# Norm sums of the projection stage: one matmul with the ones standing still, and four transfers that turn its row into columns

**Profiler page.** One profiled execution on the slowest core, in us unless ns is written; L12 is line 12 of the kernel. 1 busy time (PEld: TensorE's weight loads), 2 busy tenths in 40 slices (PEclk: granted clock), 3 DMA queues, 4 the chain that ended last, 5 costly groups with the idle time before them and its releaser, 6 DMA issues.

```text
span 3715.5 us, 78219 instructions
## 1 busy us (share of the span) xinstructions
PE 3337.9 (90%) x28170; PEld 1842.5 (50%) x28170; DVE 2903.1 (78%) x4328; ACT 1803.0 (49%) x2451; POOL 678.1 (18%) x419
## 2 busy tenths in 40 slices
PE   5667666339999999999999999999999999999978
PEld 4445444224555555555555555555555555555545
DVE  8999998657777777777777777777777777777776
ACT  5777777444444444444444444444444444444421
POOL 3544444321111110111111101111001111111110
PEclk9887788669999999999999999999999999999985
DMA  2222222542112211211221131122212222211101
GB/s 79 86 88 83 93 81 71 187 164 70 45 45 79 66 53 45 85 53 55 78 56 45 55 85 58 45 51 90 57 45 73 56 56 57 85 45 45 34 23 68
DMA packets 86099, 254.16 MB, mean 68 GB/s; under 512 B 11504, under 2 KB 20336, under 8 KB 72752
## 3 DMA queue, kind: packets, MB, share of 16 engines
q1 hardware_dynamic: 84912, 245.32, 21.8%
q0 software_dynamic: 1152, 8.39, 0.6%
HBM read 206.50 MB, written 47.19 MB: 68 GB/s over the span
## 4 chain that ended last, share of the span: by engine, by line
PE 81%; ACT 6%; issue 5%; DVE 5%; POOL 1%; DMA 1%; DVEq 0%; SPq 0%; ACTq 0%; POOLq 0%
PE bank L801 45%; PE bank L841 18%; PE bank L816 4%; PE bank L863 3%; PE bank L391 2%; PE bank L407 2%; DVE work L344 1%; PE bank L831 1%; PE bank L850 1%; POOL work L585 1%; PE bank L1313 1%; PE bank L333 1%; ACT work L234 1%; DVE small L356 1%; ACT work L373 1%
## 5 line engine op out<-in xcount | busy, mean ns | idle before, releaser
L801 PE MATMUL bank<-work 128*128 128x512 f16 x7680 | 1713.0, 379 | 0.0
L801 PEld LDWEIGHTS bank<-work 128*128 128x128 f16 x7680 | 736.3, 98 | 860.5 <-issue 1.9
L1040 DVE SCALAR_TENSOR_TENSOR work<-bank,cw,work 128x488 f32<-128x488 f32 (+2 forms) x1152 | 843.1, 732 | 281.8 <-ACT work L926 211.3
L841 PE MATMUL bank<-work 128*128 128x512 f16 x3120 | 705.0, 379 | 0.8 <-DVE acc L1023 0.8
L926 ACT ACTIVATE work<-bank,cb,cw 128x512 f32<-128x512 f32 x384 | 297.2, 774 | 745.6 <-PE bank L801 741.5
L931 ACT ACTIVATE work<-work 128x512 f32<-128x512 f32 x384 | 242.0, 630 | 733.3 <-DVE work L1040 733.3
L1099 POOL TENSOR_TENSOR work<-work 128x1024 f32<-128x1024 f32 x65 | 153.2, 2357 | 2047.4 <-ACT work L908 2047.4
L841 PEld LDWEIGHTS bank<-work 128*128 128x128 f16 x3120 | 305.2, 98 | 325.5 <-issue 0.9
L1023 DVE SCALAR_TENSOR_TENSOR acc<-bank,work,acc 128x512 f32 x260 | 194.1, 747 | 212.7 <-PE bank L841 212.5
L1053 DVE TENSOR_TENSOR_SCAN work<-work,eye 128x512 f32<-128x512 f32 x256 | 304.3, 1210 | 0.0
L391 PE MATMUL bank<-ident,work 128*128 128x128 f32 x1024 | 178.9, 332 | 137.7 <-ACT work L373 107.7
(11 more groups left out here) (144 smaller groups left out, 3558.7 us busy)
## 6 DMA issues: line engine op xcount, KB each, us to landing
work<-xt SPq DMA_DIRECT2D x64, 1024.0 KB, 4.8
work<-da SPq DMA_DIRECT2D x128, 512.0 KB, 6.8
work<-in_w_in SPq DMA_DIRECT2D x16, 768.0 KB, 4.3
w_split<-work SPq DMA_DIRECT2D x16, 768.0 KB, 3.3
work<-w_split SPq DMA_DIRECT2D x24, 512.0 KB, 3.6
acc<-in_x SPq DMA_DIRECT2D x32, 256.0 KB, 3.7
work<-in_w_in SPq DMA_DIRECT2D x16, 512.0 KB, 3.6
w_split<-work SPq DMA_DIRECT2D x16, 512.0 KB, 2.7
```

Source lines behind the costliest of these rows:

```text
L801: mm = pe.matmul(b[:, :], w_g[:, n, w_part, k, :], xT[:, par, x_part, k, :], start=s == 0, stop=s == len(steps) - 1)
L841: mm = pe.matmul(bank[6 + q % 2][:, :], yn[:, y_part, t, q * P:(q + 1) * P], w_o[:, w_part, t, :], start=s == 0, stop=s == len(steps) - 1)
L1040: dve.scalar_tensor_tensor(out=o[:, :, s:], in0=h[:, :, 0:SEQ - s], scalar=cw[:, bass.ds(i, 1), tap], in1=o[:, :, s:], op0=ALU.mult, op1=A ...
```

**Old kernel.**

| | before |
|---|---|
| time, median of 3 (lowest to highest) | 3713.01 us (3708.98 to 3715.55) |
| profiled execution, its own time | 3717.13 us |
| its span | 3715.5 us |
| PE busy | 3337.9 us (90%) |
| DVE busy | 2903.1 us (78%) |
| ACT busy | 1803.0 us (49%) |
| POOL busy | 678.1 us (18%) |
| PE share of the chain that ended last | 81% |
| granted TensorE clock from 2000 to 2450 us | 1.00 |
| PE busy from 2000 to 2450 us | 450.00 us |

**Task.**

```python
y = jnp.moveaxis(ys, 0, 1) + x * D[None, None, :, None]
y = y.reshape(B, L, I)
yg = y.reshape(B, L, G, GROUP_SIZE)          # G = 8, GROUP_SIZE = 512
var = jnp.mean(yg * yg, axis=-1, keepdims=True)
yn = (yg * lax.rsqrt(var + EPS)).reshape(B, L, I) * norm_weight
yn = yn * jax.nn.silu(gate)
out = jnp.einsum('bli,di->bld', yn, out_proj_w)
```

**Patch.**

`norm_sums` becomes one matmul: the column of ones stands and the 512 tokens of `sq` move, and the sums come out as one row of 512 on one partition. `mean_square` works on that row. Four transfers by SyncE then write 128 numbers each, from the row to a column of `ms` (one number for each partition), and GpSimd waits for these in place of DVE. In SyncE's list they stand behind `load_da` (and behind the weights of the next group) and ahead of the load of `xT`.

```diff
         ms = view(4)
+        ms_row = view(TOK, parts=1)
...
         c_rms = signal("c_rms", 1)
+        c_row = signal("c_row", 64)
...
         def norm_sums(pe, it):
             pe.wait_ge(c_ssum.sem, c_ssum.at(it, 2))
             pe.wait_ge(c_ysc.sem, c_ysc.at(it, 1))
-            for q in range(4):
-                mm = pe.matmul(bank[5][:, q:q + 1], sq[:, q * P:(q + 1) * P], ones[:, 0:1], start=True, stop=True)
-            mm.then_inc(c_norm.sem, 1)
+            pe.matmul(bank[5][0:1, :], ones[:, 0:1], sq[:, :], start=True, stop=True).then_inc(c_norm.sem, 1)
...
         def mean_square(dve, it):
             dve.wait_ge(c_norm.sem, c_norm.at(it, 1))
-            dve.tensor_scalar(ms, bank[5][:, 0:4], 1.0 / 512, EPS, ALU.mult, ALU.add).then_inc(c_rms.sem, 1)
+            dve.wait_ge(c_row.sem, c_row.at(it - 1, 64))
+            dve.sem_inc(stand, 1)
+            dve.tensor_scalar(ms_row, bank[5][0:1, :], 1.0 / 512, EPS, ALU.mult, ALU.add).then_inc(c_rms.sem, 1)
+
+        def turn_row(sp, it):
+
+            sp.wait_ge(c_rms.sem, c_rms.at(it, 1))
+            sp.sem_inc(stand, 1)
+            sp.wait_ge(c_r.sem, c_r.at(it - 1, 1))
+            sp.sem_inc(stand, 1)
+            for q in range(4):
+                sp.dma_start(ms[:, q:q + 1], ms_row[:, q * P:(q + 1) * P]).then_inc(c_row.sem, 16)
...
-            pool.wait_ge(c_rms.sem, c_rms.at(it, 1))
+            pool.wait_ge(c_row.sem, c_row.at(it, 64))
             pool.tensor_tensor(rr, ms, half_neg[:, :], ALU.pow).then_inc(c_r.sem, 1)
...
                 load_da(sp, 0 if final else u + 1, g + 1 if final else g)
+            turn_row(sp, it)
             if not (isinstance(j, int) and j == 3 and last):
...
             c_sp(sp)
+            turn_row(sp, G * TILES)
             d_sp(sp)
```

**Estimate beforehand.** The prediction took PE to set the pace in this stage, busy without a break. Its sum was 3713 + 130 (pairs of turns) + 40 (seven group ends) = about 3885 us, range 3755 to 3965; slower 0.95.

**After the run.** Run time went up by 9.4%.

| | before | after |
|---|---|---|
| time, median | 3710.99 us | 4061.93 us |
| lowest to highest, of 4 runs each | 3707.41 to 3715.55 | 4058.15 to 4071.97 |
| ratio, 95% interval | | 1.094 [1.092, 1.097] |
| span of the profiled execution | 3715.5 us | 4058.2 us |
| PE busy | 3337.9 us (90%) | 3436.4 us (85%) |

The change costs 351 us by the medians, 342.7 us between the two profiled spans, twice the 172 us that were forecast. The range went up to 3965 us and does not hold it.

What follows compares the result with a forecast made beforehand.

Steps and rivals of the forecast that it cites:

- PE saves nothing: On PE, four small products of 0.95 us become one fp32 matmul of 512 columns, 0.92 us: no saving.
- DVE's wider pass: DVE's pass over four numbers becomes one over 512: about 0.69 instead of 0.16 us, 0.53 us more.
- The transfers are late beside da: Small transfers queue behind the da load, the power ends at 2055.5 to 2057, and row_scale waits 2 to 3.5 us.
- the seven turns that end a group: Next group's gate weights (1 MB) and da lie ahead of the row: 6 us more each, 40 us.
- what a late power costs PE: PE loses 2.5 to 4 us in one turn, 1 to 2.5 us in the other; 32 pairs: 110 to 210 us.
- The term that was too small: the waits: PE's loss over 32 pairs of turns from the late row_scale, conv(4), SiLU and turn_x(2): middle 130 us.
- The other side of the forecast: Transfers don't queue, land some 3 us after issue: 3716 us, or about 3750 with 0.53 us lost every second turn.

**Why the prediction had the direction right and the size wrong.**

**The main cause.** The inverse root of every turn now passes through four transfers of 128 numbers that run while the DMA engines load da, the 1 MB that SyncE fetches for the next turn. They land 5.7 us after their issue where the same transfers, issued ahead of that load, land after 2.0 us. The power result comes too late for `row_scale`; that holds up one convolution on DVE, its SiLU on ACT and the transposes on PE, so PE stands idle 237.8 us in 63 turns, and the output products behind the waits take 80 us more at a lower granted clock: it was 0.68 to 0.86 over the 24 matmuls behind 48 of the 63 waits, and 1.00 behind the other 15. With the transfers left out the kernel took 3744 us, with the same transfers moved ahead of the da load 3747 us, against 4062 us with the change and 3711 us before.

**PE saves nothing: right, but it isn't even.** The forecast set one product of 512 columns (0.92 us) against four small ones (0.95 us busy). The one product measured 1.02 us, and PE's loads and starts around it count too. From the transposes before the sums to the projection after them, PE took 1.25 us before (2044.30 to 2045.55) and takes 1.49 us now (2048.41 to 2049.90), 0.24 us more. In 65 turns that is 16 us, where the sum had none. With the transfers left out two turns took 42.30 and 42.77 us where they took 42.05 and 42.26 us before, and the kernel 33 us more by the medians, 24 us between the profiled spans. The starts, before and then after the change:

```profile
2044.30 0.60 PE L863 MATMUL bank<-ident,work 128*128 128x128 f32 x4
...
2045.55 5.34 PE L801 MATMUL bank<-work 128*128 128x512 f16 x24
```

```profile
2048.41 0.60 PE L863 MATMUL bank<-ident,work 128*128 128x128 f32 x4
...
2049.90 5.35 PE L803 MATMUL bank<-work 128*128 128x512 f16 x24
```

**DVE's wider pass: right in size, half of it on the path.** Forecast were 0.53 us more in every second turn; the pass took 0.68 against 0.16 us, but of the 0.51 us by which the longer of two turns grew when the transfers were left out, 0.24 are PE's, so 0.27 us of DVE's reached the path.

**The transfers are late beside da: right in time, but not for their place in the queue.** The forecast had the power end 9 to 10.6 us after the start of da's issue and `row_scale` wait 2 to 3.5 us. In the turn shown the power ends 10.3 us after it (2049.45 to 2059.77) and `row_scale` waits 2.65 us. The forecast had them queue behind da. With the transfers on GpSimd's own queue they landed after 5.9 us and the kernel still took 4002 us, and with a single transfer in place of four it took 4008 us. With one queue or two, the last of the four landed 0.66 us (median) after the second of da's two transfers in an ordinary turn. So the order in SyncE's queue (60 us, nearly all of it in the seven turns that end a group, where the gate weights stand ahead as well) and the number of transfers (54 us) make the smaller part of the 351 us; the larger goes with the transfers' running while da is loaded, since with the same transfers moved ahead of that load the kernel took 3747 us. The Trainium skill, "DMA: Bandwidth & Descriptors", section "Issuing engines are not separate DMA queues", says that transfers started by different engines run on the same 16 DMA engines and interleave, and that spreading them saves only the sequencer's time to issue; with the transfers issued by GpSimd the trace agrees, 5.9 against 5.7 us to land.

**The step that failed: what a late power costs PE.** The forecast priced it as idle time alone: 2.5 to 4 us in one turn of a pair and 1 to 2.5 us in the other, 110 to 210 us in all, and 6 us more in each of the seven turns that end a group. Idle time ahead of the transposes came out inside that, at 237.8 us against at most 250; alone it would have made 3949 us (3711 + 238). The 4062 us lie above the top of the range, 3965 us, because PE also lost time while it was busy, and that stood in the sum as nothing.

**The term that was missing: the clock.** The transfers make PE wait ahead of four transposes in 63 turns. Before, PE had no gap at the transposes, and 24 matmuls behind them took 5.34 us. Now 48 of the 63 waits are followed by 24 matmuls that took 6.2 to 7.8 us, most often 7.03. In one such stretch, behind 3.56 us of idle time, the granted clock was 0.50 from 2018.0 to 2021.2, the level of 1.2 GHz; it was 1.00 before, the level of 2.4 GHz. Over the 24 matmuls it was 0.68 to 0.86 behind all 48 waits, a mixture of the two levels, and 1.00 behind the other 15, such as the 2.23 us of the next turn. The output products lost 80 us by it, a third on top of the idle time itself. In 23 of the 63 turns the four transposes right behind the wait took longer too, up to 1.12 us instead of 0.66, with the granted clock below 1.00 over them, and the transposes lost 11 us in all. The Trainium skill, "TensorE: Matmul & The Clock Gate", section "What's actually happening", says that the array's clock falls to 1.2 GHz when the array has been idle and rises again once it is busy; this trace agrees, with 0.50 behind a wait and 1.00 ahead of it.

**The term that was too small: the waits.** Of its own 110 to 210 us the forecast took 130, below their middle of 160: 4.1 us for a pair. In the pair shown the waits are 3.56 and 2.23 us, both inside what was said for one turn, but near its upper ends. In the 56 turns that do not end a group they are 3.24 us each, 6.5 us for a pair; over all 63 turns that makes 204 us where 130 were forecast. No row spoke for the lower half of the range. In the seven turns that end a group PE waits 7.3 to 10.1 us, 4.8 us more than in the others: 34 us together, where 40 were forecast.

**The sum.** 238 us of idle time (204 and 34), 80 us of longer output products, 11 us of longer transposes and 16 us of longer sums make 345 us, beside the 342.7 us between the profiled spans. The forecast had 172 us, all of it idle time of PE: 130 and 40 us where 204 and 34 were measured, and nothing for the clock and for the sums.

**The other side of the forecast.** It said that transfers which land some 3 us after their issue let the other engines absorb the wait. Moved ahead of the load they land after 2.0 us, the power starts 4.1 us after the mean square, and `row_scale` doesn't wait. The kernel then takes 3747 us, where the forecast had 3716 with the 0.53 us absorbed and 3750 without; part of DVE's wider pass and the longer sums are not absorbed.

**What stays open.** The four transfers of 512 bytes end with da whichever queue they are on. Why the DMA engines hold them back so long, in the start of their data or in the signal that they have landed, was not separated. A run with da made smaller would show whether their landing follows da's.

**What to carry to other kernels.**

A result that crosses partitions by DMA costs its landing time under the load that the DMA engines carry at that moment (2.0 us without da under way, 5.7 us with it); look for the bulk transfer that is issued just ahead of it, and issue the small one first. If it must be late, put what waits for it behind the work that doesn't: two places further down DVE's list gave back 279 of 351 us. When PE comes to stand idle for some microseconds in every turn, add to the idle time what the matmuls behind it lose in clock, here a third more.

**What the runs showed of the hardware.**

- The landing of a 512-byte transfer was 2.0 us (median) with no bulk load ahead of it and 5.7 us behind 1 MB of da on the same queue, 5.9 us beside it on another. On either queue the last of four landed 0.66 us (median) after the second of da's two transfers.
- The issue of four small transfers took SyncE 2.47 us (median) ahead of the da load and 3.49 us behind it: the issue grew too, by 1 us.
- One fp32 matmul of 512 columns with one standing column held PE 0.24 us longer than four of one column with four loads of 128x128.
